# Attention scores in four column tiles of 32 keys, quarters written out on TensorE, values read in place

### Which function is being tuned?

```python
x = x + _layernorm(_L0_attn_ref(_layernorm(x, axis=-1), Wq, Wk, Wv, Wo), axis=-1)
x = x + _layernorm(_L0_ffn_ref(_layernorm(x, axis=-1), ...), axis=-1)

def _L0_attn_ref(x, Wq, Wk, Wv, Wo):
    q = (x @ Wq).reshape(B, T, NUM_HEADS, HEAD_DIM)
    k = (x @ Wk).reshape(B, T, NUM_GROUPS, HEAD_DIM)
    v = (x @ Wv).reshape(B, T, NUM_GROUPS, HEAD_DIM)
    k = jnp.repeat(k, rep, axis=2)
    v = jnp.repeat(v, rep, axis=2)
    scores = jnp.einsum('bqhd,bkhd->bhqk', q, k) * SCALE
    weights = jax.nn.softmax(scores, axis=-1)
    out = jnp.einsum('bhqk,bkhd->bqhd', weights, v)
    return out.reshape(B, T, NUM_HEADS * HEAD_DIM) @ Wo
```

### What does the change do?

Each product of 128 keys by 512 queries becomes four of 32 keys by 512 queries, in the column tiles 0, 32, 64 and 96. The loop over the last three quarters on TensorE is written out in Python, so that all addresses and waits are constants; the loops of ScalarE and VectorE stay. The staging tile `vst` and its copies go; the weighting reads `vals`, and TensorE waits once for it.

```diff
             def score_pair(q, p):
                 g, kt, pr = p // GP, p % GP // 2, p % 2
+                keys = (q // 2) * (2 * GROUPS * CH) + (kt // CT * GROUPS + g) * CH + kt % CT * P
                 for j in range(2):
-                    last = te.matmul(banks[:, 2 * ring_of(p) + j, :],
-                                     kst[:, ds((q // 2) * (2 * GROUPS * CH) + (kt // CT * GROUPS + g) * CH + kt % CT * P, P)],
-                                     qst[:, ds((g * REP + 2 * pr + j) * TOK + q * CH, CH)],
-                                     start=True, stop=True)
+                    asked = (g * REP + 2 * pr + j) * TOK + q * CH
+                    for cg in range(P // VW):
+                        last = te.matmul(banks[cg * VW:(cg + 1) * VW, 2 * ring_of(p) + j, :],
+                                         kst[:, keys + cg * VW:keys + (cg + 1) * VW], qst[:, asked:asked + CH],
+                                         start=True, stop=True)
                 last.then_inc(scores_ready, 1)
             def weigh(q, p):
                 if kt == 0:
-                    pe.wait_ge(vst_ready, u + 1)
-                    if not (isinstance(u, int) and u == 0):
+                    if u:
                         pe.wait_ge(pv_taken, u)
                 for hh in range(REP):
-                    mm = te.matmul(banks[32 * hh:32 * hh + VW, PV_BANK, :], vst[:, g % 2, kt, :],
+                    mm = te.matmul(banks[32 * hh:32 * hh + VW, PV_BANK, :], vals[:, g, (q // 2) * KT + kt, :],
...
-                first = isinstance(q, int)
+                first = q == 0
...
+            pe.wait_ge(values_ready, 1)
             pe.wait_ge(rows_set, 32)
...
-            with te.Fori(1, QUARTERS) as q:
+            for q in range(1, QUARTERS):
                 quarter(q, {p: [step] for p, step in zip(ROUTE_AT, routing(q - 1, lambda t: ROUTE_BANK))})
...
-                link(ve.tensor_copy(vals[:, :, :, 0:HD], banks[:, V_BANK, :].rearrange("p (t g d) -> p g t d", t=TILES, g=GROUPS)))
+                ve.tensor_copy(vals[:, :, :, 0:HD], banks[:, V_BANK, :].rearrange("p (t g d) -> p g t d", t=TILES, g=GROUPS)).then_inc(values_ready, 1)
...
-            def stage_values(q, g):
-
-                ve.tensor_copy(vst[:, g % 2], vals[:, g, ds((q // 2) * KT, KT), :]).then_inc(vst_ready, 1)
```

More of the change, by code:

```diff
@@ L117, in build @@
         vals = sb("vals", [P, GROUPS, TILES, VW])
-        vst = sb("vst", [P, 2, KT, VW])
         kst = sb("kst", [STACK, CHUNKS * GROUPS * CH], BF16)
@@ L242, in build @@
         shift_stacked = sem("shift_stacked")
-        vst_ready = sem("vst_ready")
+        values_ready = sem("values_ready")
         scores_ready = sem("scores_ready")
@@ L1120, in quarter @@
                     if g == 0:
-                        stage_values(q, 0)
                         if not (isinstance(q, int) and q == 0):
@@ L1125, in quarter @@
                         take(q, g - 1)
-                    if g + 1 < GROUPS:
-                        stage_values(q, g + 1)
                     for step in route[g]:
```

### What does the profiler show before the change?

How to read it: one execution, slowest core, us unless ns; L and a number is a source line. 1 busy time by engine, 2 the same in 40 slices (tenths; PEclk the granted TensorE clock), 3 DMA queues, 4 the chain that set the end, 5 groups by cost and what they waited for, 6 DMA issues and landing times.

```text
span 546.4 us, 7961 instructions
## 1 busy us (share of the span) xinstructions
PE 465.4 (85%) x2661; PEld 204.0 (37%) x2661; DVE 202.0 (37%) x729; ACT 326.1 (60%) x413; POOL 168.8 (31%) x196
## 2 busy tenths in 40 slices
PE   3859999999999999999999857929999898999160
PEld 1412222242322323223232234517767575776020
DVE  4730200027650276502765177203343332333072
ACT  2747999989899898998989733203332222222022
POOL 4000000000207202072020742720654656557352
PEclk9957999999999999999999987868999999999786
DMA  3367699400001000010000260032344546430351
GB/s 103 96 143 182 137 291 376 147 1 2 0 2 55 24 0 0 0 54 22 0 0 1 66 216 1 15 81 78 114 124 139 166 143 187 139 115 22 125 211 58
DMA packets 50230, 49.68 MB, mean 91 GB/s; under 512 B 6263, under 2 KB 42367, under 8 KB 50202
## 3 DMA queue, kind: packets, MB, share of 16 engines
q1 hardware_dynamic: 45594, 43.22, 27.5%
q0 software_dynamic: 4608, 6.11, 3.5%
HBM read 29.64 MB, written 22.82 MB: 96 GB/s over the span
## 4 chain that ended last, share of the span: by engine, by line
PE 63%; DMA 9%; issue 8%; DVE 8%; POOL 5%; ACT 3%; SPq 2%; POOLq 0%; ACTq 0%; DVEq 0%
PE banks L743 23%; PE banks L728 23%; PE banks L901 5%; PE banks L920 5%; POOL routed_dram L482 3%; DMA region<-slots_dram 3%; DMA routed_dram<-region 3%; POOL slots_dram L473 2%; ACT probs L577 2%; PE banks L888 2%; PE banks L778 1%; SPq L395 1%; DMA probs<-routed_dram 1%; DMA kst<-ksplit 1%; PE banks L804 1%
## 5 line engine op out<-in xcount | busy, mean ns | idle before, releaser
L577 ACT ACTIVATE probs<-banks 128x1024 f32<-128x1024 f32 x256 | 248.4, 1021 | 32.1 <-PE banks L728 29.7
L728 PE MATMUL banks<-region,kst 75*128 (+1 forms) x512 | 140.8, 391 | 7.3 <-DMA kst<-ksplit 5.4
L743 PE MATMUL banks<-probs,vst 128*32 128x512 f32 x1024 | 139.0, 615 | 1.5 <-ACT probs L577 1.3
L482 POOL DMA_INDIRECT routed_dram<-region x80 | 77.7, 971 | 74.5 <-DVE region L1310 54.7
L728 PEld LDWEIGHTS banks<-region,kst 75*128 (+1 forms) x512 | 40.3, 99 | 145.8 <-issue 121.8
L473 POOL DMA_INDIRECT slots_dram<-rows,slot_u x64 | 62.5, 976 | 78.5 <-DVE slot_u L1249 60.3
L901 PE MATMUL banks<-region 128*128 128x320 f32 x256 | 77.6, 447 | 1.8 <-ACT region L625 0.9
L633 ACT ACTIVATE xnT<-banks 128x320 f32<-128x320 f32 x64 | 28.0, 437 | 83.3 <-PE banks L901 82.3
L1114 DVE COPY attT<-banks 128x512 f32<-128x512 f32 x16 | 11.1, 692 | 138.6 <-PE banks L743 138.6
L462 POOL COPY xfT<-xfTq 128x512 f32<-128x512 f32 x4 | 2.4, 610 | 193.7 <-DVE xfTq L1182 186.8
L901 PEld LDWEIGHTS banks<-region 128*128 128x128 f32 x256 | 47.0, 195 | 25.6 <-issue 10.6
(11 more groups left out here) (179 smaller groups left out, 345.5 us busy)
## 6 DMA issues: line engine op xcount, KB each, us to landing
slots_dram<-blank SPq DMA_DIRECT2D x16, 325.0 KB, 8.7
region<-slots_dram SPq DMA_DIRECT2D x32, 130.0 KB, 2.3
routed_dram<-zeros SPq DMA_DIRECT2D x16, 256.0 KB, 8.1
region<-L_ffn_wg_dram SPq DMA_DIRECT2D x16, 256.0 KB
region<-L_ffn_wu_dram SPq DMA_DIRECT2D x16, 256.0 KB
region<-L_ffn_wd_dram SPq DMA_DIRECT2D x16, 256.0 KB, 4.0
region<-qsplit SPq DMA_DIRECT2D x9, 384.0 KB
probs<-routed_dram SPq DMA_DIRECT2D x2, 1024.0 KB, 7.7
```

What stands on the lines that cost most here:

```text
L482: gp.indirect_dma_start(out=routed_dram[:, :], out_offset=bass.IndirectOffsetOnAxis(ap=xin[:, k % XR, c, D + 1:ROW].bitcast(U32), axis=0), ...
L577: sc.activation(probs[:, p % PBUFS, :], banks[:, s:s + 2, :].rearrange("p a n -> p (a n)"), ACT.Exp, scale=SCALE).then_inc(exp_done, 1)
L728: last = te.matmul(banks[:, 2 * ring_of(p) + j, :], kst[:, ds((q // 2) * (2 * GROUPS * CH) + (kt // CT * GROUPS + g) * CH + kt % CT * P, P ...
L743: mm = te.matmul(banks[32 * hh:32 * hh + VW, PV_BANK, :], vst[:, g % 2, kt, :], probs[:, (p - 1 + hh // 2) % PBUFS, hh % 2 * CH:(hh % 2 + ...
```

### How fast was the old version?

| | |
|---|---|
| time, median of three runs | 544.8 us (543.32 to 547.52) |
| the profiled execution's own time | 548.18 us |
| its span | 546.4 us |
| TensorE products (PE) busy | 465.4 us (85%), 2661 records |
| TensorE weight loads (PEld) busy | 204.0 us (37%), 2661 records |
| ScalarE (ACT) busy | 326.1 us (60%) |
| VectorE (DVE) busy | 202.0 us (37%) |
| mean granted TensorE clock | 0.938 of full speed |

### What did the forecast say?

ScalarE and TensorE were taken as almost equally loaded between 34 and 311 us. Savings of 4 us a quarter, 12 us in three, plus about 1 us at the start gave 544.8 - 13 = 532 us, range 521 to 547.

### Faster or slower?

Faster: a run takes 2.7% less time than it did.

The changed kernel takes 530.86 us (median of 4 runs, 529.46 to 532.38) against 545.81 us before: 0.973 of the time, 95% interval 0.969 to 0.977.

The account below looks back on a forecast made before the run.

Parts of the forecast that it names:

- Sixteen small score products take what four large ones took: Scores on TensorE: small products in column tiles stream side by side, so 16 take what four large ones took.
- TensorE saves 0.15 to 0.2 us in two pairs: Weighting to scores on TensorE: each load and product follows its own tile, replacing a 0.84 us wait; 0.15 to 0.2 us less.
- ScalarE takes 1.96 us for two exponentials and hides the gain where nothing else runs: Undisturbed stretches: ScalarE takes 17.67 us for 18 exponentials, 1.96 us for two, and hides TensorE's saving there.
- In a quarter the nine routing steps give 1.2 and 0.6 us, the boundary between quarters, written out, 1 us, regained lead the rest: 4 us: Per quarter: six consecutive routing steps about 1.2 us, three later 0.6, written-out boundary about 1; with TensorE's regained lead, 4 us.
- 12 us in the last three quarters of the queries, 1 us in the first: Whole kernel: 4 us a quarter, 12 us in three, and about 1 us in the slow-clocked start.
- The copies of the values into the staging tile end no wait: Staging copies on VectorE: they end no wait; no saving is given for them.

### Why was the prediction right, and which steps of it failed?

The main cause of the outcome: before, weighting (four tiles of 32 columns) and scores (the whole array) changed TensorE's tile shape twice in every two pairs (a pair is two score products and one exponential), and each change cost 0.11 to 0.15 us. In equal tiles the same work takes 1.72 us instead of 1.97, and where no routing step is put in, ScalarE's own pace of 1.84 to 1.86 us becomes the limit. With only the scores put back to 128 keys the kernel took 544.89 us, 0.998 of the kernel before (interval 0.994 to 1.001), where the whole change takes 530.86 us. With one product of each pair in tiles and the other in the whole array, so with four changes, two pairs took 2.19 us at the full clock. The Trainium skill, TensorEngine Tiling (Array Packing), Tiling Modes, says that changing the tiling mode, and not merely the tile, drains the engine. By that, scores in two tiles of 64 keys should have kept the wait, and the run agrees: 0.98 + 0.99 us for two pairs and 553.08 us. Tiled scores with the later quarters kept as a loop were not measured; what the tiles would gain there without the writing out is open.

The forecast was 532 us and 530.86 us came. The mechanism on TensorE was foreseen; that the number came so near was luck, as two steps failed and their errors cancelled. Point by point:

- *Sixteen small score products take what four large ones took.* Right: eight small ones take 0.43 us where they follow their own shape, as two large ones did.
- *TensorE saves 0.15 to 0.2 us in two pairs, as score loads need no longer wait for the weighting to leave the array.* Right in kind, too small: 0.25 us. The first score weights are now loaded 0.30 us after those of the weighting, not 0.84 us. The step looked mainly at the change from weighting to scores; the change back to the weighting costs as much again (0.99 us for a weighting behind full-array scores, 0.86 us behind tiled ones).
- *ScalarE takes 1.96 us for two exponentials and hides the gain where nothing else runs.* This step failed. I took the spacing of the exponentials for ScalarE's own pace, but TensorE set it; the chain of waits of the kernel before has 0.97 + 1.00 us of TensorE there and no ScalarE. ScalarE can do two in 1.84 us (39 in 35.87 us in the first quarter of the changed kernel, with nothing else in the chain), and 18 in 16.74 us instead of 17.67 in a later quarter, so 0.10 us in two pairs came through exactly where I had put nothing.
- *In a quarter the nine routing steps give 1.2 and 0.6 us, the boundary between quarters, written out, 1 us, regained lead the rest: 4 us.* This failed too. In the six consecutive steps the distance of two exponentials went from 2.41 to 2.43 us, since a full-array transpose between tiled scores brings both changes of shape back. With these transposes replaced by plain products with the identity, two exponentials came 0.33 us closer together when those products were in tiles than when they were in the whole array (2.60 against 2.93 us). Written-out quarters with full-array scores left a later quarter at 68.68 us, so writing out alone gave nothing.
- *12 us in the last three quarters of the queries, 1 us in the first.* A later quarter went from 68.68 to 66.0 us and the three from 207.1 to 198.9 us, so by 8.2 us; the first went from 64.41 to 60.35 us, so by 4.1 us, against an execution of the kernel before with a like stretch of half clock. The sum, 12.2 us, is near the 13 us forecast because one term was 3.8 us too large and the other 3.1 us too small.
- *The copies of the values into the staging tile end no wait.* Consistent with the run that dropped them and kept full-array scores (68.68 us for a later quarter, as before); not tested alone.

The spans of the two first profiles differ by 15.8 us, not 12.2. In the first profile of the kernel before, the first quarter took 68.17 us, against 64.41 in another execution of the same kernel: these 3.8 us are the clock's start, not the change's. Against that other execution (544.85 us, span 543.1 us) the changed kernel's span of 530.6 us is 12.5 us shorter, and 12.2 of them lie in the four quarters. The medians differ by 14.95 us, 2.5 us more than these two executions (544.85 and 532.38 us): the one of the changed kernel was the slowest of its four, 1.5 us above their median, and the other was 1.0 us below the median of the kernel before. What differed in the executions without a trace is open.

### What carries over to other kernels?

Where small tiled products alternate with full-array ones, look in TensorE's chain for pieces that are longer right behind another tile shape; giving both the same shape can be worth more than it costs in instructions. Count the shape changes of every stretch, before and after, with all neighbours: a full-array transpose put into a tiled stretch brings them back. And an engine whose instructions seem to touch at an even distance need not be the limit: ScalarE's records before were 1.02 us long at a distance of 0.98 us and showed no gap, and still TensorE set that distance. The chain of waits named TensorE alone there. That is a hint and no proof, as it named TensorE in the later quarters of the changed kernel too; the length of its pieces told the two apart, 0.86 us for a weighting that does not wait and 0.97 us for one that I read as waiting.

### What did the runs show of the hardware that I had not expected?

- Two tiles of 64 columns are a shape of their own against four of 32 and against the whole array: in a routing step that passed 32, 64, 128, 64 and 32 columns every piece was 0.12 to 0.15 us longer than the same work behind its own shape in the other kernels (scores 0.55 against 0.43 us, transposes 0.59 against 0.44, weighting 0.99 to 1.00 against 0.86).
- A change of shape took no more time at the half clock. There two pairs took 3.69 us in the kernel before, with two changes, and 3.92 us with one product of each pair in tiles and the other in the whole array, with four: 0.23 us for two more changes. At the full clock it was 1.97 and 2.19 us, so 0.22.
- A busy TensorE can stay at half clock for long. With one product of each pair in tiles and the other in the whole array, the granted clock was 0.50 of full speed (1.2 GHz) from the first scores until about 158 us, with TensorE busy for 55.00 of 55.00 us between 60 and 115 us, and 1.00 (2.4 GHz) from about 162 us on. The rise came near the start of the second quarter. That was one execution, and why the clock rose no sooner is open; in the profiles of the other kernels it rose after some 6 to 7 us of scores, and in one execution of the kernel before after some 14 us.
